# Two-part products for five expert chunks and the recurrence input, with the gates of tile t+2 made between chunks ten and eleven

**Profiler page.** How to read it: one execution, slowest core, us unless ns; L and a number is a source line. 1 busy time by engine, 2 the same in 40 slices (tenths; PEclk the granted TensorE clock), 3 DMA queues, 4 the chain that set the end, 5 groups by cost and what they waited for, 6 DMA issues and landing times.

```text
span 264.1 us, 2374 instructions
## 1 busy us (share of the span) xinstructions
PE 246.0 (93%) x806; PEld 142.3 (54%) x806; DVE 175.4 (66%) x267; ACT 118.2 (45%) x150; POOL 10.6 (4%) x36
## 2 busy tenths in 40 slices
PE   3679799999999999999999999999999999897985
PEld 1324256565665555656755556557554565553433
DVE  0698879599997853498977633878465537625343
ACT  1667457959442344483433316835313153331121
POOL 7600000000000000000000000000000000000000
PEclk9887999999999999999999999999999999999999
DMA  6960062000059201000491001002870020090011
GB/s 188 392 258 0 1 231 83 10 0 0 0 150 375 117 0 40 2 1 0 156 413 71 2 0 79 0 0 63 299 281 0 0 81 1 13 295 14 0 79 40
DMA packets 9163, 24.68 MB, mean 93 GB/s; under 512 B 1344, under 2 KB 2368, under 8 KB 9024
## 3 DMA queue, kind: packets, MB, share of 16 engines
q1 hardware_dynamic: 8832, 24.26, 25.5%
q10 hardware_dynamic: 288, 0.27, 0.3%
q0 software_dynamic: 32, 0.00, 0.1%
HBM read 22.31 MB, written 2.23 MB: 93 GB/s over the span
## 4 chain that ended last, share of the span: by engine, by line
PE 84%; DVE 8%; ACT 4%; issue 2%; DMA 1%; DVEq 0%
PE acc L762 29%; PE pair L756 28%; PE pair L762 15%; PE pair L837 5%; PE pair L778 3%; PE pair L862 1%; DMA X<-xT 1%; DVE act L608 1%; ACT act L371 1%; PE pair L941 1%; DVE Cb L489 0%; ACT L422 0%; ACT L420 0%; DVE g_rows L505 0%; DVE post L614 0%
## 5 line engine op out<-in xcount | busy, mean ns | idle before, releaser
L371 ACT ACTIVATE act<-pair 128x1024 f32<-128x1024 f32 (+1 forms) x60 | 51.4, 858 | 111.0 <-PE pair L756 105.1
L762 PE MATMUL acc<-act,wd_sb 128*128 128x512 f32 x192 | 90.3, 592 | 0.0
L756 PE MATMUL pair<-xs_hi,w_hi 128*128 128x512 f32 x112 | 52.6, 539 | 1.4 <-DVE act L608 1.4
L762 PEld LDWEIGHTS acc<-act,wd_sb 128*128 128x128 f32 x192 | 36.3, 189 | 31.3 <-issue 28.0
L605 DVE TENSOR_TENSOR act<-act,g_rows 128x1024 f32<-128x1024 f32 (+1 forms) x30 | 30.3, 1008 | 32.2 <-ACT act L371 32.2
L756 PE MATMUL pair<-xs_hi,w_lo 128*128 128x512 f32 x112 | 36.3, 394 | 0.0
L756 PE MATMUL pair<-xs_lo,w_hi 128*128 128x512 f32 x112 | 36.0, 391 | 0.0
L756 PEld LDWEIGHTS pair<-xs_hi,w_hi 128*128 128x128 f32 x112 | 20.4, 189 | 21.9 <-issue 16.0
L762 PE MATMUL pair<-X,w_sb 128*128 128x512 f32 x48 | 26.2, 684 | 4.5 <-DMA X<-xT 4.5
L605 DVE TENSOR_TENSOR act<-act,w_sb 128x1024 f32<-128x1024 f32 (+1 forms) x10 | 10.1, 1011 | 22.3 <-ACT act L371 22.3
L756 PEld LDWEIGHTS pair<-xs_hi,w_lo 128*128 128x128 f32 x112 | 21.0, 188 | 6.5 <-issue 2.2
(11 more groups left out here) (143 smaller groups left out, 234.8 us busy)
## 6 DMA issues: line engine op xcount, KB each, us to landing
g_rows<-gates_dram SPq DMA_DIRECT2D x18, 512.0 KB, 6.8
g_rows<-gates_dram SPq DMA_DIRECT2D x12, 256.0 KB, 4.4
w_sb<-gates_dram SPq DMA_DIRECT2D x6, 512.0 KB, 8.9
X<-xT SPq DMA_DIRECT2D x3, 512.0 KB, 10.4
outT<-post SPq DMA_DIRECT2D x3, 512.0 KB, 2.6
w_sb<-w SPq DMA_DIRECT2D x1, 1088.0 KB, 9.7
post<-w SPq DMA_DIRECT2D x2, 512.0 KB, 6.1
w_sb<-gates_dram SPq DMA_DIRECT2D x4, 256.0 KB, 4.6
```

Of the source, the lines that this page charges most:

```text
L371: nc.scalar.activation(act[:, k % 4, 0:n], ps[:, 0:n], ACT.Silu if k < NS else ACT.Gelu).then_inc(read, 1)
L756: mm = nc.tensor.matmul(ps[:, c], w, x[:, c], start=first and w is w_hi and x is x_hi, stop=last and x is x_lo)
L762: mm = nc.tensor.matmul(ps[:, c], w, x[:, c], start=first, stop=last)
```

**Starting point.**

| what | value |
|---|---|
| median time | 265.89 us |
| profiled execution's own time | 266.15 us |
| its span in the trace | 264.1 us |
| PE busy | 246.0 us (93%) |
| DVE (VectorE) busy | 175.4 us (66%) |
| ACT (ScalarE) busy | 118.2 us (45%) |
| chain that ended last | PE 84%, DVE 8%, ACT 4%, issue 2%, DMA 1% |
| mean granted TensorE clock | 0.987 |

**Task.**

```python
# layer 0: gated recurrence over the 32 steps
f = sigmoid(x @ W_f.T + b_f); i = sigmoid(x @ W_i.T + b_i)
fn, inorm = f / (f + i + EPS), i / (f + i + EPS)
info = inorm * (x @ W_h.T + b_h)
x = x + cumsum(scaling(fn) * info) + cumprod(fn) * cond      # scaling: product of the later fn
# layer 1: 2 shared experts of 256, 8 routed experts of 128, top 2 of 8
s = sigmoid(concat(x, cond) @ W_router.T); top2 of s + router_bias; gates = s_sel / sum(s_sel)
x = x + (shared(x) / 2 + sum_e (gelu(x @ r_w1[e].T) @ r_w2[e].T) * gates[e]) / 4
# layer 2: modulated product;  layer 3: base matrix + rank-8 update for each batch
x = x + (x * ys) @ weight * d
x = x + x @ (base + XA @ XB.T)
```

**Patch.**

`LAG` stays 3. Down products of chunks 6 to 10 in tiles 1 to 4, and the f, i and c products of tiles 2 to 4, are made of three float32r products. Their operands are split: ScalarE rounds (`h_hi`, `x0_hi`), VectorE subtracts (`h_lo`, `x0_lo`); the weights are split once, in tiles 0 and 1. Scores of tile t+1 and gates of tile t+2 move to just after chunk 9, c of tile t+2 to just after chunk 10. Layers 2 and 3 of tile t-1 move one chunk earlier. `xm` shares its buffer with `x3` and `y` with `um`.

```diff
+SPLIT = (6, 7, 8, 9, 10)
-GATES_AT, MOD_AT, RANK_AT, LAST_AT = 2, 5, 7, 9
+GATES_AT, MOD_AT, RANK_AT, LAST_AT = 2, 4, 6, 8
+SIGMOID_AT = 9
...
-        x2, xm, x3, um, y = (post[:, i * T:(i + 1) * T] for i in range(5))
+        x2, x3, um = (post[:, i * T:(i + 1) * T] for i in range(3))
+        xm, y = x3, um
...
 # ScalarE
             def activate(t, k):
...
-                if t > 0 or k >= 4:
-                    a.wait_ge(chunk_done, t * NK + k - 4 + 1)
+                old = (t, k - 4) if k >= 4 else (t - 1, k + NK - 4)
+                if old[0] >= 1 and old[1] in SPLIT:
+                    a.wait_ge(hid_lo, split_count(*old))
+                elif old[0] >= 0:
+                    a.wait_ge(chunk_done, old[0] * NK + old[1] + 1)
...
+            def round_hidden(t, k):
+                n = TILES[t][1]
+                a.wait_ge(gated, t * NE + k - NS + 1)
+                before = split_before(t, k)
+                if before is not None:
+                    a.wait_ge(chunk_done, before[0] * NK + before[1] + 1)
+                i = (split_count(t, k) - 1) % LAG
+                nc.scalar.copy(h_hi[:, i, 0:n], act[:, k % 4, 0:n]).then_inc(hid_hi, 1)
+
+            def round_first_input(t):
+                a.wait_ge(x_in[t], 16)
+                if t > 2:
+                    wait_filled(a, f"c{t - 1}")
+                nc.scalar.copy(x0_hi[:, 0:TILES[t][1]], tile(X, t)).then_inc(x0_rounded, 1)
...
             for t in range(NT):
-                if t > 0:
-                    a.preload_act_table_set("sigmoid_and_others")
-                scores(t)
-                if t > 0 and t + 1 < NT:
-                    gates(t + 1)
...
                     activate(t, k)
+                    if t > 0 and k - 1 in SPLIT:
+                        round_hidden(t, k - 1)
+                    if k == 6 and t + 2 < NT:
+                        round_first_input(t + 2)
...
+                    if k == SIGMOID_AT and t + 1 < NT:
+                        a.preload_act_table_set("sigmoid_and_others")
+                        scores(t + 1)
+                        if t + 2 < NT:
+                            gates(t + 2)
+                        a.preload_act_table_set("gelu_and_others")
 # VectorE
+            def split_hidden(t, k):
...
+                v.wait_ge(hid_hi, c)
+                nc.vector.tensor_tensor(h_lo[:, i, 0:n], act[:, k % 4, 0:n], h_hi[:, i, 0:n].bitcast(F32),
+                                        ALU.subtract).then_inc(hid_lo, 1)
...
             for t in range(NT):
                 more = t + 1 < NT
-                route_first(t)
-                route_second(t)
-                if t > 0 and more:
-                    sum_gates(t + 1)
-                route_gates(t)
                 if t > 0 and more:
-                    candidate(t + 1)
                     normalise(t + 1)
                 for k in range(NK):
                     multiply(t, k)
+                    if t > 0 and k - 1 in SPLIT:
+                        split_hidden(t, k - 1)
...
+                        if k == 8 and t + 2 < NT:
+                            split_first_input(t + 2)
                         if k == 9:
                             split_input(t + 1)
+                        if k == SIGMOID_AT:
+                            route_first(t + 1)
+                            if t + 2 < NT:
+                                sum_gates(t + 2)
+                            route_second(t + 1)
+                        if k == SIGMOID_AT + 1 and t + 2 < NT:
+                            candidate(t + 2)
+                        if k == SIGMOID_AT + 2:
+                            route_gates(t + 1)
+                    if t == 0 and k in (9, 10):
+                        split_w1(k - 9)
...
 # TensorE: project(t, m), collect(t, k) and the list
+                if t < 2:
+                    whole_product(ps, w0_sb[:, c], tile(X, t), TILES[t][1]).then_inc(full, 1)
+                else:
+                    pe.wait_ge(w0_split, 1)
+                    pe.wait_ge(x0_split, t - 1)
+                    split_product(ps, w0_hi[:, c], w0_lo[:, c], x0_hi, x0_lo, TILES[t][1]).then_inc(full, 1)
...
+                if t == 0 or k not in SPLIT:
+                    mm = whole_product(acc, wd_sb[:, i * P:(i + 1) * P], act[:, k % 4, :], n, first, last)
+                else:
...
+                    mm = split_product(acc, wd_hi[:, w], wd_lo[:, w], h_hi[:, i, :], h_lo[:, i, :], n, first, last,
+                                       before_lo=lambda: pe.wait_ge(hid_lo, count))
...
-                if t + 1 < NT:
-                    logits(t + 1)
-                if t + 2 < NT:
-                    project(t + 2, 0)
-                    project(t + 2, 1)
+                    if k == SIGMOID_AT:
+                        if t + 1 < NT:
+                            logits(t + 1)
+                        if t + 2 < NT:
+                            project(t + 2, 0)
+                            project(t + 2, 1)
+                    if k == SIGMOID_AT + 1 and t + 2 < NT:
+                        project(t + 2, 2)
```

More of the change, by code:

```diff
@@ L53 @@
             USES.append(f"g{_t}.{_k}")
-        if _k == 0 and _t + 1 < NT:
-            USES.append(f"c{_t + 1}")
+        if _t == 0 and _k == 0:
+            USES.append("c1")
         if _t == 0:
@@ L59 @@
             USES += {MOD_AT: [f"mod{_t - 1}"], RANK_AT: [f"rank{_t - 1}"], LAST_AT: [f"last{_t - 1}"]}.get(_k, [])
[L60 to L63, removed]
+        if _k == SIGMOID_AT and _t + 1 < NT:
+            USES.append(f"logits{_t + 1}")
+        if _k == SIGMOID_AT and _t + 2 < NT:
+            USES += [f"f{_t + 2}", f"i{_t + 2}"]
+        if _k == SIGMOID_AT + 1 and _t + 2 < NT:
+            USES.append(f"c{_t + 2}")
 USES += [f"mod{NT - 1}", f"rank{NT - 1}", f"last{NT - 1}"]
@@ L83, in build @@
         act = sb("act", [P, 4, T])
+        h_hi = sb("h_hi", [P, LAG, T], F32R)
+        h_lo = sb("h_lo", [P, LAG, T], F32R)
+        x0_hi = sb("x0_hi", [P, T], F32R)
+        x0_lo = sb("x0_lo", [P, T], F32R)
+        w0_hi = sb("w0_hi", [P, 3 * P], F32R)
+        w0_lo = sb("w0_lo", [P, 3 * P], F32R)
+        wd_hi = sb("wd_hi", [P, len(SPLIT) * P], F32R)
+        wd_lo = sb("wd_lo", [P, len(SPLIT) * P], F32R)
         Fb = sb("Fb", [P, T])
@@ L91, in build @@
         mask_H = sb("mask_H", [P, T])
-        post = sb("post", [P, 5 * T])
+        post = sb("post", [P, 3 * T])
         w0_sb = sb("w0_sb", [P, 3 * P])
@@ L115, in build @@
         rs = sb("rs", [P, 2])
-        xn = sb("xn", [P, P])
         aeT = sb("aeT", [P, B])
@@ L119, in build @@
         ysT = sb("ysT", [P, B])
-        ysq = sb("ysq", [P, B])
-        wsq = sb("wsq", [P, P])
+        ysq, wsq, xn = (act[:, 3, i * P:(i + 1) * P] for i in range(3))
         dT = sb("dT", [P, B])
@@ L130, in build @@
         gate_rows = [g_rows[:, e, :] for e in range(6)] + [w3_sb[:, P + i * T:P + (i + 1) * T] for i in range(2)]
-        assert B * RANK == T and SPLIT_BLOCKS * P <= 3 * T
+        assert B * RANK == T and SPLIT_BLOCKS * P <= 2 * T
         class Layer0:
@@ L192, in build @@
         chunk_done = sem("chunk_done")
+        hid_hi, hid_lo = sem("hid_hi"), sem("hid_lo")
+        x0_rounded, x0_split = sem("x0_rounded"), sem("x0_split")
+        w0_rounded, w0_split, wd_rounded, wd_split = (
+            sem("w0_rounded"), sem("w0_split"), sem("wd_rounded"), sem("wd_split"))
         x2_ready, xm_ready, x3_ready, um_ready = sem("x2_ready"), sem("xm_ready"), sem("x3_ready"), sem("um_ready")
@@ L236, in take_pair, with split_count, split_before @@
             return pair[s], filled[s]
+        def split_count(t, k):
+            return (t - 1) * len(SPLIT) + SPLIT.index(k) + 1
+        def split_before(t, k):
+            c = split_count(t, k) - LAG - 1
+            return (c // len(SPLIT) + 1, SPLIT[c % len(SPLIT)]) if c >= 0 else None
         block = ctx.enter_context(nc.Block())
@@ L393, in output @@
                 ps, read = wait_filled(a, f"last{t}")
-                if t > 0:
-                    a.wait_ge(y_out, 16 * t)
                 nc.scalar.copy(y[:, 0:n], ps[:, 0:n]).then_inc(read, 1)
@@ L411, in _ @@
             gates(1)
+            scores(0)
+            nc.scalar.copy(w0_hi[:, :], w0_sb[:, :]).then_inc(w0_rounded, 1)
             for t in range(NT):
-                if t > 0:
-                    a.preload_act_table_set("sigmoid_and_others")
-                scores(t)
-                if t > 0 and t + 1 < NT:
-                    gates(t + 1)
                 if t + 1 < NT:
@@ L426, in _ @@
                         add_eps(t + 1)
-                    if k == 2:
+                    if k == GATES_AT:
                         store_gates(t)
@@ L445, in _ @@
                             round_w1(k - 7)
+                        if k == 10:
+                            a.wait_ge(wd_in, 16)
+                            c = slice((SPLIT[0] - NS) * P, (SPLIT[-1] + 1 - NS) * P)
```

(87 more changed lines are left out.)

**Outcome.** Change in run time: -2.9%.

The kernel after takes 258.37 us (median, 258.32 to 258.67) against 265.98 us beside it: ratio 0.9706, 95% interval 0.9676 to 0.9735, faster by 7.6 us. The forecast was 259.9 us, range 257.0 to 264.0.

The account below looks back on a forecast made before the run. The prediction took PE to bound the kernel: 265.9 us less 9.0 from cheaper products plus 3.0 lost in waits gives 259.9 us, range 257.0 to 264.0.

Parts of the forecast that it names:

- the bound: In the stretch of a middle tile PE is busy 54.96 of 55 us, so PE work that disappears shortens the time.
- the size of the saving: Splitting saves 0.36 us per product: 6.3 us for 17.5 down products, 2.7 for 7.5 of f, i, c; together 9.0.
- VectorE's and ScalarE's new work: Per middle tile about six subtractions of 1.22 us and six casts of about 1.1; middle tiles lose only a few tenths.
- VectorE's slack behind chunk 9: Where sums, routing, candidate, splits and normalise queue up, the slack shrinks to about 1 us.
- the loss: All waits PE was expected to gain across the kernel, counted as 3 us against the 9.0 us saved.
- the turn from tile 0 to tile 1: Up weights' split queues behind routing and gates, tile 1's first multiply comes later; PE, waiting for its pair, loses 2 to 4 us.
- The way to the other side: DVE's in-order list behind chunk 9 delays each tile's first multiply; PE stands 3 to 4 us at three turns, about 267; slower: 0.12.

**Why the prediction was right, and where it was off.**

**The main cause.** The kernel ran 7.6 us faster, 265.98 to 258.37 us, because TensorE bounds it and the equal of 25 products of 1024 columns became cheaper: a plain float32 one takes 1.73 us from start to start, one made of three float32r products 1.36 to 1.37. With the new order but all of these products plain the kernel took 265.76 us, as before to within about 1 us; with only the down products of five chunks split it took 260.34 us, and with f, i and c split as well 258.37. From the first transpose of the gates to the end, where the kernels before and after and the one with only down products split had the full granted clock, the three-part down products gave 5.59 us and f, i and c 2.38. So the cheaper products are the cause, and the order is worth nothing that could be measured.

The Trainium skill, "FP8 and Floating Point Precision", section "TensorE Precision Notes", says that true FP32 takes four passes through the array. That fits the trace: 1.73 us for two column blocks is 0.216 us for each of eight passes. Three passes instead of four would save a quarter, an estimate of 0.43 us from that section's count. The trace shows less: three float32r products need six instructions of 0.227 to 0.228 us each, and the saving is 0.36 us.

**Right: the bound and the size of the saving.** The forecast called TensorE busy 54.96 of 55 us and reckoned 9.0 us for the 25 products. With the span cut at the transpose of the gates, which stands ahead of chunk 2 of each tile in both kernels, the middle tiles gave 2.79, 2.28 and 1.65 us where the sum said 2.88, 2.34 and 1.80.

**Right: VectorE's and ScalarE's new work is hidden in the middle tiles.** Without the subtractions, 21.7 us of VectorE's work, those stretches changed by 0.13 us at most. In one tile VectorE is at 46.0 of 50.8 us and still costs PE nothing. The forecast also saw VectorE's slack behind chunk 9 shrink to about 1 us: from the end of the first multiply of tile 2 to the transpose that follows it was 3.0 us and is 1.4 (118.77 to 120.13). That it is hidden because collects stand three chunks behind is argued; no run changed that distance.

**Off: the loss, 3 us forecast, 1.3 to 1.4 measured (the gain 6.0 forecast, 7.6 measured).** The term that was mis-sized is the turn from tile 0 to tile 1, put at 2 to 4 us. It fell short of its products by 0.43 us (0.65 gained, 1.08 reckoned). The low part of the up weights now stood behind the routing and came 5.5 us later; with it moved ahead of the routing this stretch shrank from 40.15 to 39.15 us, so its lateness cost 1.0 us. The forecast had seen that queue. Its error was what came next: it made the first multiply of tile 1 so late that PE would stand for its pair for 2 us or more. That multiply ran at 68.03 us against 66.93 before, and the transpose that needed its pair ran at 69.31, just behind its end at 69.25: with the low part moved, the profile lists 0.19 us of waiting there. The kernel before had itself waited 0.53 us for this multiply, at 68.19, and that wait is gone; this is why the stretch fell short by less than the 1.0 us that the late low part cost.

**Not foreseen: the last tile.** All of the new subtractions of products' operands together cost 1.0 us (257.36 us without them; 226.17 against 227.24 from the first transpose on), and 0.86 of it lay behind the last transpose. The forecast put nothing there. The last tile is 512 columns wide but the mask of the tile before is still 1024 wide, 1.22 us, and it had come to stand behind a subtraction of 0.68 us; PE waited 0.74 us for it. With mask and subtraction swapped the wait was gone and the stretch fell from 37.01 to 36.44 us. The other 0.29 us lie in the last collects, which follow each other with no chunk between them: the product that reads the last subtraction's result starts 0.06 us behind its end, 0.42 us after the product before it instead of 0.23. On the other hand a wait of 0.8 us for a gated product at the start of that tile, which the kernel before had, is gone after. Together these would leave the stretch almost at its sum of 0.90 us; it gained 0.60, so about 0.3 us there is not accounted for. The casts on ScalarE, which also come ahead of the last products, were not taken out by themselves.

**The way to the other side** was PE standing 3 to 4 us at each of three turns. It did not happen: no wait of PE is to be seen at the second and third turn, and the old order with the same split products took 258.55 us, within 0.2 us of the change whole, so the order neither saves nor costs enough to matter.

**What stays open.** The start, up to the first transpose, took 28.68 to 29.82 us over the eight profiled executions. Most of that spread goes with the granted clock from 20 to 30 us (0.66 to 0.68 in the three longest, 0.83 in the others), which no edit aimed at. The kernels before and after both had 0.83; the 0.27 us between them are within the 0.55 by which starts at that clock differ and are not explained. The single fixes at the first turn and in the last tile are shown in their stretches, not by the medians (257.76 and 257.95 us), whose ranges meet that of the change whole; both fixes together were not run.

**What to carry to other kernels.**

Where TensorE is busy all the time, count the passes: a float32 product in three parts saves a fifth of its time if the split of its operands fits under the slack of the other engines, and the sum over products is then a good forecast. Price an added operation by the wait it stands in front of, not by the share of busy time: 22 us of new VectorE work cost 1 us, nearly all in the last tile, where it stood ahead of a mask that PE was about to read and right ahead of the last products. Look first at the narrow tile at the end, where PE has half the work and the leftovers of the wide tile do not shrink. And compare traces from a point behind the start, at equal granted clock, when an effect is smaller than the scatter of whole times.

**What the runs showed that was not expected.**

- A float32r matmul of 512 columns is spaced 0.227 to 0.228 us, a pass of a plain float32 one 0.216 us, at the same full clock.
- VectorE operations of 1.22 us follow each other at 1.14 us (107.53, 108.67, 109.81 in the kernel after), so a queue of them is some 7% shorter than the sum of their durations.
- The kernel with plain products and the new order scattered over 3 us (264.76 to 267.9 in 10 runs), the kernel before beside it over nearly as much (265.79 to 268.25 in 13). The profiled execution at 267.9 us had a granted clock of 0.86 in its last 12 us, where a group of four matmuls of 256 columns, 1.40 us elsewhere, took 1.92.
